# Graph attention on one core: an earlier preparation of each run of 30 tiles, and other rows for the empty slots

**Profiler page.** How to read it: one execution, slowest core, us unless ns; L and a number is a source line. 1 busy time by engine, 2 the same in 40 slices (tenths; PEclk the granted TensorE clock), 3 DMA queues, 4 the chain that set the end, 5 groups by cost and what they waited for, 6 DMA issues and landing times. The chain is left out here.

```text
span 2169.3 us, 30058 instructions
## 1 busy us (share of the span) xinstructions
PE 1602.1 (74%) x8230; PEld 1065.5 (49%) x8230; DVE 1361.4 (63%) x4055; ACT 670.3 (31%) x2201; POOL 1022.5 (47%) x1024
## 2 busy tenths in 40 slices
PE   6577886147778677765448798888978885599996
PEld 6455662124445444443324464655646554466654
DVE  8797779447777778668456646467464668632322
ACT  2223430044746547455300111112111122233332
POOL 3001210377777777730377755456455510055553
PEclk9799997566776767667757787878978877599998
DMA  4212210244444444440545433434334433733332
GB/s 120 74 56 79 97 63 1 88 122 123 123 140 122 131 134 123 139 52 20 190 139 162 142 96 114 116 89 133 96 113 116 95 36 107 256 62 57 54 57 30
DMA packets 112588, 220.38 MB, mean 102 GB/s; under 512 B 30943, under 2 KB 73102, under 8 KB 112302
## 3 DMA queue, kind: packets, MB, share of 16 engines
q0 software_dynamic: 53952, 133.20, 25.6%
q1 hardware_dynamic: 45224, 72.14, 9.6%
q10 hardware_dynamic: 13254, 13.12, 2.0%
HBM read 190.85 MB, written 28.47 MB: 101 GB/s over the span
## 5 line engine op out<-in xcount | busy, mean ns | idle before, releaser
L949 POOL DMA_INDIRECT rows_h<-table,src_col x840 | 828.2, 986 | 606.2 <-PE ps_o L1253 216.9
L1253 PE MATMUL ps_o<-rows_h,to_dst 128*128 128x260 f32 (+1 forms) x1680 | 639.3, 504 | 130.3 <-DVE acc L1098 65.5
L1098 DVE TENSOR_TENSOR acc<-acc,ps_o 128x260 f32 (+1 forms) x840 | 355.2, 423 | 254.7 <-PE ps_o L1253 200.2
L1253 PEld LDWEIGHTS ps_o<-rows_h,to_dst 128*128 128x128 f32 x1680 | 357.1, 241 | 290.2 <-issue 143.5
L1158 ACT ACTIVATE rows_h<-rows_h 128x64 f32<-128x64 f32 x1260 | 301.9, 332 | 0.0
L1080 DVE TENSOR_SCALAR to_dst<-iota_row,dst_col,weight 128x128 f32<-128x128 f32 x420 | 141.7, 353 | 18.9 <-issue 11.8
L1914 POOL DMA_INDIRECT out<-add,into_i x56 | 88.4, 1578 | 106.5 <-DVE add L2071 92.6
L1074 DVE TENSOR_SCALAR to_dst<-iota_row,dst_col 128x128 f32<-128x128 f32 x420 | 121.3, 302 | 15.4 <-issue 11.0
L1513 ACT ACTIVATE mix_gT<-ps_up,mix_b_col 128x512 f32<-128x512 f32 (+1 forms) x56 | 36.0, 643 | 238.8 <-PE ps_up L1605 238.8
L2193 PE MATMUL ps_xt<-ffn_w,add 128*128 x224 | 108.1, 605 | 0.7 <-ACT add L2121 0.7
L1605 PE MATMUL ps_up<-mix_hnT,mix_w 128*128 128x512 f32 (+1 forms) x224 | 107.4, 607 | 0.0
(11 more groups left out here) (507 smaller groups left out, 2713.3 us busy)
## 6 DMA issues: line engine op xcount, KB each, us to landing
dst_b<-dst_row SPq DMA_DIRECT2D x28, 960.0 KB, 5.3
rows_h<-table,src_col POOLq DMA_INDIRECT x840, 2.9
lo_b<-lo_row SPq DMA_DIRECT2D x20, 640.0 KB, 4.0
ffn_w<-in_L_ffn_W SPq DMA_DIRECT2D x2, 4096.0 KB, 21.2
mix_xg<-xn_rows ACTq DMA_DIRECT2D x12, 514.0 KB, 4.3
table<-tabrow POOLq DMA_DIRECT2D x25, 130.0 KB, 2.6
table<-tabrow SPq DMA_DIRECT2D x25, 129.0 KB, 2.4
xn_rows<-by_run POOLq DMA_DIRECT2D x5, 642.5 KB, 5.0
```

The costliest lines, as they stand in the source:

```text
L949: pool.indirect_dma_start(rows[:, t % ROWS, :], None, table, bass.IndirectOffsetOnAxis(k["src_col"][:, t:t + 1], 0)).then_inc(gathered[t / ...
L1098: dve.tensor_tensor(at, at, ps_o[t % OUTS][:, 0:W], ALU.add).then_inc(S["added"], 1)
L1253: pe.matmul(ps_o[t % OUTS][:, 0:W], to_dst[:, t % RING, :], rows[:, t % ROWS, :], start=True, stop=True).then_inc(S["summed"], 1)
```

**Timings so far.**

| what | value |
|---|---|
| median time | 2173.88 us |
| profiled execution | 2171.07 us, span 2169.3 us |
| busy share: PE, DVE, ACT, POOL | 74%, 63%, 31%, 47% |
| first copy of logits in layer 1, last one | 446.7 us, 954.7 us |
| gathers on GpSimd, both layers | 840, 828.2 us busy, mean 986 ns |
| sums on TensorE, both layers | 1680 passes, 639.3 us busy, mean 504 ns |

**Reference program.**

```python
xn = layernorm(x)                              # x: 3125 x 256; src, dst: 50000 edges, dst sorted
x = x + gnn(xn, src, dst) + mixer(xn)          # mixer: attention with 4 reduced keys, then an FFN
x = x + top2_of_8_experts(layernorm(x))

def gat(x, src, dst, W, a_src, a_dst, b):      # gnn = gat with 4 heads, layernorm, relu, gat with 1 head
    h  = (x @ W).reshape(n, heads, ch)
    es, ed = (h * a_src).sum(-1), (h * a_dst).sum(-1)
    e  = leaky_relu(es[src] + ed[dst], 0.2)
    w  = exp(e - segment_max(e, dst)[dst])     # softmax over the edges of one dst
    alpha = w / segment_sum(w, dst)[dst]
    return segment_sum(h[src] * alpha, dst) + b
```

**Modification.** In the first layer the preparation takes the order that the second layer has already: the own logits of the destinations (`find`, L1187) come first, then the copy and the maxima. Its first step moves from behind tile 19 to behind tile 8 of the run; ScalarE copies the next run's logits behind the message of tile 14 instead of tile 29. The exponent stays behind the last message, and the correction of the running sum (`old_less`, `spread_scale`) moves to the run's end. In the sort, the source code of an edge is shifted so that it is never 0, and slots that hold 0 are given row 24 x partition in place of row 1562.

```diff
@@ -230,6 +230,8 @@
         mark = sb("mark", [P, TILES])
         spare = before_flat[:].bitcast(F32)
         unmarked, filled, late = (spare[0:TR, x * 512:(x + 1) * 512] for x in range(3))
+        above, vacant = (spare[:, x * 512:x * 512 + TILES] for x in range(2))
+        own_row = sb("own_row", [P, 1])
         dst_out = sb("dst_out", [TR, 4 * P], BF16)
         last, blank, carry = sb("last", [1, TR]), sb("blank", [1, TR]), sb("carry", [1, TR + 1])
         mark_h = lo_b[:].rearrange("p y w -> p (y w)")[:, 0:TILES * HEADS1]
@@ -370,6 +372,7 @@
                 dve.wait_ge(S["consts"], 9)
                 own.did(dve.tensor_copy(ident16[:], ident[:]))
                 own.did(dve.memset(ones16[:], 1.0))
+                own.did(dve.tensor_scalar(own_row[:], iota_col[:], float(N // P), -float(MID), ALU.mult, ALU.add))
                 for q in range(QUAD):
                     own.did(dve.tensor_scalar(not_after[:, q, :], below[:], -1.0, None, ALU.add))
 
@@ -378,8 +381,9 @@
                 link(dve.tensor_scalar(part_i[:], dst_raw, P - 1, None, ALU.bitwise_and))
                 dve.tensor_copy(lo[:], part_i[:]).then_inc(S["keyed"], 1)
                 own.did(dve.tensor_copy(lo16[:], part_i[:]))
-                own.did(dve.tensor_scalar(src16[:], src_raw, -float(MID), None, ALU.add))
-                own.settle()
+                own.did(dve.tensor_scalar(far[:], src_raw, float(MID), None, ALU.is_ge))
+                link(dve.tensor_scalar(src16[:], src_raw, -float(MID), None, ALU.add))
+                link(dve.tensor_tensor(src16[:], src16[:], far[:], ALU.add))
                 link(dve.tensor_scalar(part_i[:], dst_raw, 7, None, ALU.arith_shift_right))
                 own.did(dve.tensor_copy(hi16[:], part_i[:]))
                 link(dve.tensor_scalar(far[:], part_i[:], float(NT), FAR_TILE, ALU.is_ge, ALU.mult))
@@ -554,7 +558,11 @@
                     dve.tensor_scalar(at_tile[:, y, :], tile16[:], m_tile[:, j:j + 1], None, ALU.is_equal).then_inc(S["m_tile_set"], 1)
 
                 dve.wait_ge(S["placed"], EC)
-                own.did(dve.tensor_scalar(k["src_col"][:], ps_src[:, 0:TILES], float(MID), None, ALU.add))
+                own.did(dve.tensor_scalar(above[:], ps_src[:, 0:TILES], 0.0, None, ALU.is_gt))
+                own.did(dve.tensor_scalar(vacant[:], ps_src[:, 0:TILES], 0.0, own_row[:, 0:1], ALU.is_equal, ALU.mult))
+                own.settle()
+                link(dve.scalar_tensor_tensor(above[:], ps_src[:, 0:TILES], float(MID), above[:], ALU.add, ALU.subtract))
+                link(dve.tensor_tensor(k["src_col"][:], above[:], vacant[:], ALU.add))
                 dve.wait_ge(S["marked"], MARKS)
                 dve.tensor_copy(mark[:], ps_mark[:, 0:TILES]).then_inc(S["mark_set"], 1)
                 dve.tensor_copy(mark_h.rearrange("p (t h) -> p t h", h=HEADS1),
@@ -902,8 +910,6 @@
             ps_x, ps_ed, ps_s, ps_m = pt("ps_x"), pt("ps_ed"), pt("ps_s"), pt("ps_m")
             ends_l, ends_r = ps_s[0:1, 0:KH], ps_s[0:1, P:P + KH]
             in_l, in_r, ps_scale = ps_s[0:KH, 2 * P:2 * P + 1], ps_s[0:KH, 2 * P + 1:2 * P + 2], ps_s[:, 2 * P + 4:2 * P + 4 + H]
-            at_x, at_find, at_ends, at_carry, at_most, at_scale = 1, 2, 3, 5, 7, 10
-            at_max, at_chain, at_join, at_logits, at_old = 2, 4, 6, 8, 9
             mixer = None
         else:
             ps_run = pt("ps_run")
@@ -911,8 +917,6 @@
             ps_x, ps_ed, ps_m = ps_run, ps_run[:, P:m], ps_run[:, m:z]
             ends_l, ends_r = ps_run[0:1, 0:KH], ps_run[0:1, m:z]
             in_l, in_r, ps_scale = ps_run[0:KH, z:z + 1], ps_run[0:KH, z + 1:z + 2], ps_run[:, z + 2:z + 2 + H]
-            at_x, at_find, at_ends, at_carry, at_most, at_scale = 6, 1, 8, 10, 12, 15
-            at_max, at_chain, at_join, at_logits, at_old = 7, 9, 11, 13, 14
             mixer = Mixer(nc, a, k, sb, s, pt, side, mixed)
         names = ("sum_own", "acc_zero", "x_set", "ed_split", "onehot_in", "edge_set", "ed_found", "ends_set", "x_turned", "ends_turned",
                  "carry_set", "carry_turned", "most_set", "most_turned", "drop_set", "w_set", "old_set", "factor_set",
@@ -921,7 +925,9 @@
         gathered = [s(f"gathered{y}") for y in range(2)]
         dst_in = s("dst_in")
         dst_rows = dst_row.rearrange("(c n) -> c n", n=K * P)
-        STEP = K - 1 - at_scale
+        at_x, at_find, at_ends, at_carry, at_most, at_scale = 6, 1, 8, 10, 12, 15
+        at_max, at_chain, at_join, at_logits, at_old = 7, 9, 11, 13, 14
+        STEP = K - 1 - at_scale - (6 if wide else 0)
 
         def by_dve(t):
             return wide and t % ON_DVE == ON_DVE - 1
@@ -1035,6 +1041,10 @@
                         link(dve.tensor_tensor(old[:], old[:], top_l[0:1, 0, :], ALU.subtract))
                         dve.tensor_scalar(old[:], old[:], k["goes_on"][0:1, c:c + 1], None, ALU.mult).then_inc(S["old_set"], 1)
                         own.did(dve.tensor_scalar(was_dst[:], iota_row[0:1, :], k["dst_col"][0:1, c * K:c * K + 1], None, ALU.is_equal))
+
+                def old_less(c):
+
+                    if c > 0:
                         dve.wait_ge(S["factor_set"], c)
                         link(dve.tensor_scalar(factor[:], factor[:], -1.0, None, ALU.add))
                         dve.sem_inc(S["less_set"], 1)
@@ -1065,6 +1075,8 @@
                         logits(c)
                     if step == at_old:
                         old_top(c)
+                        if not wide:
+                            old_less(c)
 
                 def onehot(t):
 
@@ -1121,6 +1133,8 @@
                             add(t - LAG, blocks[(i - LAG) % REG])
                         if i >= STEP and c + 1 < RUNS:
                             prepare(c + 1, i - STEP)
+                        if wide and i == K + LAG - 1 and c + 1 < RUNS:
+                            old_less(c + 1)
                         if mixer and i < K:
                             mixer.dve_slot(dve, own, t)
 
@@ -1162,9 +1176,9 @@
                 for c in range(RUNS):
                     for i in range(K):
                         message(c * K + i)
-                        if i == (K - 1 if wide else STEP + at_x) and c + 1 < RUNS:
+                        if i == STEP + at_x and c + 1 < RUNS:
                             flatten_x(c + 1)
-                        if i == max(STEP + at_old, K - 1 if wide else 0) and c + 1 < RUNS:
+                        if i == (K - 1 if wide else STEP + at_old) and c + 1 < RUNS:
                             weigh(c + 1)
                         if mixer:
                             mixer.act_slot(act, c * K + i)
@@ -1236,7 +1250,7 @@
                         find(c, step - at_find)
                     if step == at_most:
                         turn_most(c)
-                    if step == at_scale:
+                    if step == at_scale and not wide:
                         spread_scale(c)
 
                 def total(t):
@@ -1259,6 +1273,8 @@
                         total(c * K + i)
                         if i >= STEP and c + 1 < RUNS:
                             prepare(c + 1, i - STEP)
+                        if wide and i == K - 1 and c + 1 < RUNS:
+                            spread_scale(c + 1)
                         if mixer:
                             mixer.pe_slot(pe, c * K + i)
 
```

**Predicted.** The prediction took GpSimd's gathers to bound the first layer, at 38.4 us a run. Its terms, -5 + 3 + 2 = 0, gave no change: 2174 us, 8 in 10 between 2165 and 2187.

**After the run.** Change in run time: +1.4%.

The kernel takes 2206.07 us (four runs, 2204.37 to 2207.89) against 2174.16 us before: ratio 1.0144, interval 1.0126 to 1.0162. It is slower by 1.4%. The profiled execution took 2204.37 us.

What follows compares the result with a forecast made beforehand.

Steps and rivals of the forecast that it cites:

- The step that failed: Layer 1: 13 of the 14 runs gain nothing from an earlier start, since GpSimd's gathers need 38.4 us a run.
- The rival: In layer 1, a mid-run wait holds back 15 low-clock tiles, runs 2 to 3 us longer, 2205 us; slower: 0.30.
- The last gather, -5 us: End of layer 1: ScalarE's 7.39 us wait for the last gather shrinks by about 5 us with spread rows.
- The sort, +2 us: Sort before layer 1: four to five added VectorE passes of about 400 columns cost about 2 us.
- The end of the layer, +3 us: End of layer 1: five more unsummed tiles cost 6 us, 3 of them hidden in the preparation, leaving +3 us.
- The second layer, no change: Layer 2: it keeps its order and its gathers are not at their limit, so no change.

**Why the prediction was wrong.**

The prediction was 2174 us, 2165 to 2187, no change; measured was 2206.07 us. **The main cause is the new order on TensorE in the first layer: the own logits of the destinations are found first, in five groups of six multiplications, each group with six block numbers loaded into TensorE's registers and operands addressed by them, in the middle of a dense stretch of tile sums.** With the block numbers as constants and every multiplication kept, the same kernel took 2167.19 us (ratio to the kernel before 0.9992); with the old order restored and the early copy of the logits kept, 2169.65 us (1.0004); with the new order kept and its start put back by six tiles, 2196.76 us (1.0115). The load and the addressing were changed together, and which of them costs more is not known.

- *The step that failed: 13 of the 14 runs of layer 1 were given no change, since the gathers on GpSimd set the pace.* Half right. The gathers need 38.4 us for a run, and removing work did not bring the kernel below their pace. But a limit by the gathers bounds only the gain. Whether the changed run still fits under it was not worked out for the sum, which has no term for these 13 runs. The kernel before needed 36.3 us from exponent to exponent in a run whose copy waited for no gather, some 2 us of slack; the changed one needs 42.0 us. Thirteen runs cost 38.3 us. The prediction also read the copy of the logits as waiting for a gather in each run; the copies at 756.24 and 910.03 us did not wait, which shows how near the run's own work was to the gathers' pace.
- *The multiplications that find the own logits, moved ahead of the maxima,* had no term at all. Inside the preparation, nine tiles and the chain from the turn of the logits to the exponent took 13.8 us with them and, in the changed kernel, 12.2 us without them, so they were nearly free there: without them TensorE stands for VectorE's scans instead, 1.43 us at a time. In front of the chain, five tiles and five groups take 10.2 us, and TensorE stands 3.05 us before them, against 3.7 us for the same work without the loads. About half of the stand is the wait for VectorE's large comparison, which makes the input of these multiplications; with that comparison five tiles earlier the ratio to the kernel before was 1.0097 instead of 1.0144.
- *TensorE's clock* accounts for a part of those 10.2 us. The granted clock was 0.61 on average there (its levels are 0.5 and 1.0 of full speed, 1.2 and 2.4 GHz) and 1.00 in the same stretch without the loads; a tile took 1.21 us at the lower level and 0.68 at the higher. In the changed kernel it fell behind the stand of 3.05 us and one tile more, with the earlier comparison behind a gap of 0.98 us. The Trainium skill, "TensorE: Matmul & The Clock Gate", section "Loop structure matters more than you think", says that the loop nest decides whether multiplications stay warm: the good case has them back to back, the bad one has a long wait in front of each. This trace agrees in kind, though its gaps are short: in one and the same loop order the tiles took 0.69 us without the loads and mostly 1.21 us with them and their gaps of 0.3 to 0.5 us. The clock is not the whole loss. A group of six took 0.86 to 0.90 us with the loads at the full clock and 0.30 us without them at the same clock. And with the start put back by six tiles the mean sum is 536 ns, as in the fast kernels, and the kernel is still 1.2% slower.
- *The rival was that the copy of the logits in mid-run holds back 15 tiles on ScalarE and VectorE, which then run at the low clock; it gave 2205 us.* The price was right, the mechanism mostly not, so the agreement of the number is luck. The copy behind tile 14 is there too in the two kernels that took 2169.65 and 2167.19 us, and in the changed kernel ScalarE hardly waits at it after six runs. That tiles run at the low clock is true, but among the multiplications that find the own logits it goes with the loads. The chance of 0.30 for a slower kernel was low for a run whose slack was 2 us.
- *The last gather, -5 us.* Right: in the kernel before with the other rows for the empty slots alone, the wait of 7.39 us is gone, layer 1 is 5.3 us shorter and the kernel took 2164.40 us (ratio 0.9972, sort included). In the changed kernel the last gather no longer decides anything.
- *The sort, +2 us.* Right, 2.3 us here, and 0.9 to 2.6 us in the other kernels with the same sort.
- *The end of the layer, +3 us.* Right in kind, 4.5 us behind the last exponent, and the same in the kernel with the old order and the early copy (36.1 us against 31.5). So the early copy does not pay even in the old order: 2169.65 us, against 2164.40 us for the other rows alone (ratios 1.0004 and 0.9972).
- *The first run* was not in the sum: its exponent comes 4.3 us earlier behind the start of the layer. Its own logits are found while the first gathers are awaited.
- *The second layer, no change.* It became 6.7 us shorter (760.2 to 753.5), TensorE being busy for 5.6 us less. The kernels with the changed layer code show 753 to 757 us and the one with the rows alone 759.1. No run was made for it: this is open.

**What to carry to other kernels.**

When one engine bounds a loop, work out how much slack each of the others has per turn, and charge the change against the smallest slack; "off the path" held here for 2 us of 39. Multiplications addressed by freshly loaded registers were cheap here inside a chain that waits for another engine (under 2 us a run), and dear in the middle of a dense stretch: before moving such work out of a chain, look at what ran beside it. The page of the kernel before held a hint: its second layer has the order that was copied, and there TensorE stands 50.6 us in front of the same multiplications (L1187 `ps_run`), against 12.7 us in the first. A lead in a ring hides a slower turn for a while (five runs here), so read the late turns, or how the wait shrinks from turn to turn, and not the first.

**What the runs showed of the hardware that was not expected.**

Six small multiplications with block numbers loaded for them and operands addressed by them, between tiles of a dense stretch, make a tile and its group cost 2.04 us instead of 0.74 (10.2 and 3.7 us for five). Three things add up: the group itself takes 0.81 to 0.90 us instead of 0.30, the gaps in front are 0.3 to 1 us, and the tiles run at half clock for the most part. The group's length does not follow the clock: 0.86 us at a granted clock of 1.00 and, right behind the two turns of the maxima's ends in the old order, 0.41 us at 0.50. Why it is shorter there no run shows.

The wait for the last gathers, in the kernel whose empty slots all read one row, was 7.39 us, and it is gone with spread rows. And a gather beside the large match of VectorE is held up, in the timeline of the changed kernel:

```profile
686.31 1.22 DVE L977 TENSOR_SCALAR to_edge<-dst_b,iota_col 128x3840 bf16<-128x3840 bf16 x1
686.63 1.72 POOL L955 DMA_INDIRECT rows_h<-table,src_col  x1 [0.30 <-issue]
...
688.65 0.95 POOL L955 DMA_INDIRECT rows_h<-table,src_col  x1 [0.30 <-issue]
```

Its usual 0.95 us becomes 1.72 us next to the comparison of 3840 bf16 columns, and in the other runs of the layer 1.37 to 1.85 us. The Trainium skill, "SBUF — State Buffer", section "SBUF: two separate sides", says that GpSimd cannot write descriptors while VectorE runs an operation in a two-port mode. The delay here fits that, once a run, but which mode VectorE was in no trace shows, and no experiment was made on it.
